# Expert preparation moved into the last attention block, with a reordered attention part and a new last pass

### What is the reference?

```python
x = x + _layernorm(_L1_attn_ref(_layernorm(x), ...))   # layer 3: RWKV time mixing and channel mixing
x = x + _layernorm(_L1_ffn_ref(_layernorm(x), ...))    # layer 4: mixture of experts

# layer 3, inside: h = rmsnorm(x); k, v, r from h mixed with its shifted self
#   wkv = scan over time of (a + ekt*vt) / (b + ekt + 1e-8);  x = x + (r*wkv) @ W_out
#   h = rmsnorm(x); k2 = relu(xk @ W_key2)**2;  x + sigmoid(xr @ W_recept2) * (k2 @ W_value2)
# layer 4, inside: 8 experts, each token uses its best two
#   topv, topi = top_k(xt @ Wg.T, 2);  w = softmax(topv)
#   eo[e] = (silu(xt @ W1[e].T + b1[e]) * (xt @ W2[e].T + b2[e])) @ W3[e].T + b3[e]
#   out = sum over the two experts of w * eo
```

### What was edited?

- GpSimd's order in an attention block: the scatter of two blocks back follows the squares as a whole. It used to stand ahead of them in two pieces. Two semaphores and two `pos_i` tiles replace one each.
- ScalarE takes the root of the routing norm after the first key product, not the third; VectorE takes the shift that needs it just before a division.
- Bias, fill rows, tile tables, the first two experts and the first eight row loads are issued in the attention part's program block. Filler rows are 5 x 128 for each expert, written before block 7 is scattered; that scatter waits for all of them.
- An expert's six weight pieces lie side by side in DRAM and on the chip, so that one transfer loads them.
- The last pass has a buffer for each of the eight blocks; a partition holds consecutive tokens; ScalarE does the scaling.

```diff
 # GpSimd, attention part
-            for i in range(NBLK + 2):
-                if 1 <= i <= NBLK:
+            for i in range(NBLK):
+                if i >= 1:
                     residual_add(i - 1)
-                if i >= 2:
-                    scatter(i - 2, range(0, 6))
-                if i < NBLK:
-                    h2_step(i)
-                    mix_r_low(i)
-                if i >= 2:
-                    scatter(i - 2, range(6, 2 * TPB))
-                if i < NBLK:
-                    squares_low(i)
+                h2_step(i)
+                mix_r_low(i)
...
+                squares_low(i)
                 if i >= 2:
+                    scatter(i - 2)
+            residual_add(NBLK - 1)
+            scatter(NBLK - 2)
+            pool.wait_ge(e_filled, 16 * (1 + EXP * (BLK // P + 1)))
+            scatter(NBLK - 1)
 # ScalarE, attention part
-                    if past_one and m == 2:
+                    if past_one and m == 0:
                         xr_root(i - 1)
 # SyncE, attention part
+            sp.wait_ge(c_wo, 2 * NBLK)
+            for e in range(FIRST):
+                sp.dma_start(experts[:, e, :].bitcast(fp32), expert_w[:, e * EW:(e + 1) * EW]).then_inc(e_w_first, 16)
+            sp.dma_start(rowc[:, :], rowc_in).then_inc(e_rowc, 16)
+            store(NBLK - 2)
+            sp.wait_ge(e_zero, 1)
...
+            sp.wait_ge(e_fill, 1)
+            sp.dma_start(routed[EXP * REGION:, :], fill[:, :]).then_inc(e_filled, 16)
+            sp.wait_ge(e_free, 1)
+            for e in range(EXP):
+                free = sp.value_load(free_reg[0:1, e:e + 1], min_val=e * REGION, max_val=e * REGION + N_TOK - BLK)
+                for n in range(BLK // P + 1):
+                    sp.dma_start(routed[bass.ds(free + n * P, P), :], fill[:, :]).then_inc(e_filled, 16)
+            store(NBLK - 1)
...
+            sp.wait_ge(e_tab, 3)
+            for n in range(2):
+                sp.wait_ge(r_sc[n], 16 * 2 * TPB * (NBLK // 2))
+            for u in range(U):
+                row = sp.value_load(row_reg[0:1, u:u + 1], min_val=0, max_val=EXP * REGION)
+                sp.dma_start(rows4[u][:, :], routed[bass.ds(row, P), :]).then_inc(e_ld[u], 16)
 # VectorE, attention part
+                    scan_quotient(i + 1, 0, (lambda: xr_shift(i - 1)) if past_one else None)
+                elif past_one:
                     xr_shift(i - 1)
+                if i == NBLK - 1:
+                    expert_prep()
+                if i == NBLK:
+                    expert_bias()
...
+                    if i == NBLK - 1:
+                        dve.wait_ge(r_run, i)
+                        cp(free_reg[:, :], taken[0:1, :]).then_inc(e_free, 1)
                     positions(i - 1)
+            dve.wait_ge(r_run, NBLK)
+            expert_tables()
 # ScalarE, expert part
+            for e in range(FIRST, EXP):
+                act.dma_start(experts[:, e, :].bitcast(fp32), expert_w[:, e * EW:(e + 1) * EW]).then_inc(e_w_rest, 16)
             x_high(0, 0)
             x_high(1, 1)
-            act.wait_ge(e_rows_on, 1)
-            load_experts(act, FIRST, EXP, e_w_rest)
 # last pass: ScalarE
+            for b in range(NBLK):
+                act.wait_ge(f_v, b + 1)
+                fn(fr[b % 2][:, :], fv[b % 2][:, :], ACT.Sqrt).then_inc(f_r, 1)
+                act.wait_ge(f_s, b + 1)
+                for t in range(TPB):
+                    last = fn(fy[b][:, t, 0:D], fy[b][:, t, 0:D], ACT.Identity, scale=fr[b % 2][:, t:t + 1], bias=fs[b % 2][:, t:t + 1])
+                last.then_inc(f_on, 1)
 # last pass: SyncE
+            for b in range(NBLK):
+                sp.dma_start(fy[b][:, :, :].rearrange("p t d -> p (t d)"), own_rows(expert_out, b, 2)).then_inc(f_ld[b], 16)
+                sp.dma_start(fx[b][:, :, :].rearrange("p t d -> p (t d)"), own_rows(x3_dram, b)).then_inc(f_ld[b], 16)
+            for b in range(NBLK):
                 sp.wait_ge(f_done, b + 1)
+                sp.dma_start(own_rows(out, b), fx[b][:, :, :].rearrange("p t d -> p (t d)")).then_inc(f_st, 16)
 # last pass: VectorE
+            for b in range(NBLK):
+                rows_stats(b)
+                if b:
+                    rows_out(b - 1)
+                rows_shift(b)
+            rows_out(NBLK - 1)
```

More of the change, by code:

```diff
@@ L129, in build @@
         routed = nc.dram_tensor("routed_rows", [EXP * REGION + P, ROW], fp32, kind="Internal").ap()
+        shift_dram = nc.dram_tensor("x_after_mixing_shift", [N_TOK // P, P], fp32, kind="Internal").ap()
         expert_out = nc.dram_tensor("expert_rows", [2 * N_TOK + N_TILES * P, D], fp32, kind="Internal").ap()
[L133 to L136, removed]
+        HI, LO = DC * FF, DC * FF // 2
+        EW = 3 * (HI + LO)
+        expert_w = nc.dram_tensor("expert_weights", [P, EXP * EW], fp32, kind="Internal").ap()
+        expert_pieces = [(m_in, half * PIECE, n * HI + half * PIECE, 3 * HI + n * LO + half * PIECE // 2)
+                         for n, m_in in enumerate((m1_in, m2_in, m3_in)) for half in range(HI // PIECE)]
         ident = sb("ident", [P, P])
@@ L295, in split_expert @@
             def split_expert(e):
-                for k, (src, hi, lo, col) in enumerate(expert_pieces):
+                for k, (src, col, hi, lo) in enumerate(expert_pieces):
                     if not (isinstance(e, int) and e == 0 and k == 0):
@@ L820, in build @@
         w_out = [sb(f"w_out_{s}", [P, DC, D], fp32r) for s in ("hi", "lo")]
+        y_rms = sb("y_rms", [P, TPB, D])
+        EXT = BLK + 2
+        hT = [sb(f"hT_{s}", [P, DC, EXT], fp32r) for s in ("hi", "lo")]
         w_r2 = [sb(f"w_r2_{s}", [P, DC, D], fp32r) for s in ("hi", "lo")]
@@ L861, in build @@
         gap, e_gap, gate0, gate1 = (sb(n, [P, TPB]) for n in ("gap", "e_gap", "gate0", "gate1"))
-        pos_f, pos_i = sb("pos_f", [P, 2 * TPB]), sb("pos_i", [P, 2 * TPB], i32)
+        pos_f, pos_i = sb("pos_f", [P, 2 * TPB]), [sb(f"pos_i{n}", [P, 2 * TPB], i32) for n in range(2)]
+        ek2, e_r = sb("ek2", [P, DC, 2, BLK]), sb("e_r", [P, DC, BLK])
+        ekn = sb("ekn", [P, 1 + DC, BLK])
+        st_a, st_b = sb("st_a", [P, DC, EXT]), sb("st_b", [P, DC, EXT])
+        rw = [sb(f"rw_{s}", [P, DC, BLK], fp32r) for s in ("hi", "lo")]
         stage = {}
@@ L870, in build @@
         fold = [sb(f"fold_{n}", [P, DC * D], at=place["o3"] + n * 4 * DC * D) for n in range(2)]
+        FIRST = 2
+        experts = sb("experts", [P, EXP, EW], fp32r, at=shared_from)
+        assert shared_from + FIRST * EW * 4 <= place["w_r2_hi"]
+        STRIP = 32
+        BIAS = [(0, FF), (FF, FF), (2 * FF, D)]
+        U = 8
+        after_scan, cursor[0] = cursor[0], place["ek2"]
+        biases, rowc = sb("biases", [P, FF], bf16), sb("rowc", [P, 1 + PARTS])
+        row_expert = sb("row_expert", [P, P])
+        fill, fill_i = sb("fill", [P, ROW]), sb("fill_i", [P, 1], i32)
+        tile_no, tile_no_i = sb("tile_no", [P, N_TILES]), sb("tile_no_i", [P, N_TILES], i32)
+        ends = sb("ends", [P, EXP])
+        past = sb("past", [P, N_TILES, EXP])
+        expert_of, start_of, row_of = (sb(n, [P, N_TILES]) for n in ("expert_of", "start_of", "row_of"))
+        expert_reg, row_reg = sb("expert_reg", [1, N_TILES], i32), sb("row_reg", [1, N_TILES], i32)
+        free_reg = sb("free_reg", [1, EXP], i32)
+        rows4 = [sb(f"rows{n}", [P, ROW]) for n in range(U)]
+        tile_row = sb("tile_row", [P, N_TILES])
+        wait_for, need_reg = sb("wait_for", [P, N_TILES]), sb("need_reg", [1, N_TILES], i32)
+        bias_f, bias_p = sb("bias_f", [P, FF]), sb("bias_p", [P, FF], bf16)
+        count, ones8 = sb("count", [P, EXP]), sb("ones8", [P, EXP])
+        valid = sb("valid", [P, N_TILES])
+        shift_t = sb("shift_t", [N_TOK // P, P])
+        early_end = cursor[0]
+        assert early_end <= after_scan
+        cursor[0] = after_scan
         later_weights = (("out", w_out), ("k2", w_k2), ("r2", w_r2), ("v2", w_v2))
@@ L901, in build @@
         c_steps, c_dve_on, r_pool_on = sem("c_vector_steps"), sem("c_vector_goes_on"), sem("r_pool_goes_on")
+        e_bias, e_rowc, e_prep, e_shs = sem("e_bias_loaded"), sem("e_rowc_loaded"), sem("e_prep_steps"), sem("e_shift_stored")
+        e_iota, e_zero, e_fill, e_free = sem("e_iotas"), sem("e_bias_zeroed"), sem("e_fill_ready"), sem("e_free_rows_known")
+        e_tab, e_filled, e_sht, e_shc, e_shr = (sem("e_tables"), sem("e_filled"), sem("e_shift_transposed"), sem("e_shift_copied"),
+                                                sem("e_shift_ready"))
+        e_w_first = nc.alloc_semaphore("e_first_experts_loaded")
+        e_ld = [nc.alloc_semaphore(f"e_rows_loaded{n}") for n in range(U)]
         r_iota, r_wg = sem("r_iotas"), sem("r_gate_loaded")
@@ L905, in build @@
         r_dv, r_ex, r_m, r_rank = sem("r_gap"), sem("r_exp"), sem("r_chosen"), sem("r_rank_product")
-        r_run, r_pos, r_sc = sem("r_ranks_read"), sem("r_positions"), sem("r_scattered")
```

(165 more changed lines are left out.)

153 lines of the change are left out of this document (40 added, 113 removed).

### Where does the old version spend its time?

One profiled execution on the slowest core, in us unless ns is written; L12 is line 12 of the kernel. 1 busy time (PEld: TensorE's weight loads), 2 busy tenths in 40 slices (PEclk: granted clock), 3 DMA queues, 4 the chain that ended last, 5 costly groups with the idle time before them and its releaser, 6 DMA issues. The chain is left out here.

```text
span 1889.8 us, 27397 instructions
## 1 busy us (share of the span) xinstructions
PE 1559.9 (83%) x8340; PEld 1244.6 (66%) x8377; DVE 1238.1 (66%) x3022; ACT 811.4 (43%) x1285; POOL 505.7 (27%) x427
## 2 busy tenths in 40 slices
PE   2598989899999999945998988886509999999930
PEld 1487878787777778844887887776506666666620
DVE  7556665666666666437777988877325666666658
ACT  4444444444444444223675666755403333333310
POOL 0111212121212131213445454555311111111121
PEclk8799999999999999976999999998759999999975
DMA  7110212020303030211001100000048111111146
GB/s 281 37 49 30 80 30 80 13 97 2 107 3 108 2 108 2 96 72 58 1 23 46 40 25 27 35 35 35 34 169 344 49 48 50 48 48 49 38 159 211
DMA packets 73411, 130.73 MB, mean 69 GB/s; under 512 B 7641, under 2 KB 48881, under 8 KB 70945
## 3 DMA queue, kind: packets, MB, share of 16 engines
q1 hardware_dynamic: 65856, 96.29, 15.1%
q0 software_dynamic: 6528, 17.97, 2.6%
q10 hardware_dynamic: 864, 14.16, 1.8%
HBM read 77.77 MB, written 50.61 MB: 68 GB/s over the span
## 5 line engine op out<-in xcount | busy, mean ns | idle before, releaser
L421 PE MATMUL bank<-ha_hi,h1w 128*128 128x512 f32 x512 | 200.7, 392 | 8.3 <-DVE ha_lo L709 7.1
L421 PE MATMUL bank<-hb_lo,h2w 128*128 128x512 f32 x512 | 199.4, 390 | 1.1 <-issue 1.1
L421 PE MATMUL bank<-hb_hi,h2w 128*128 128x512 f32 x512 | 199.8, 390 | 0.0
L421 PE MATMUL bank<-ha_lo,h1w 128*128 128x512 f32 x512 | 199.4, 389 | 0.0
L558 ACT ACTIVATE f<-bank,vecs 128x512 f32<-128x512 f32 x128 | 87.4, 689 | 231.4 <-PE bank L421 223.5
L1783 POOL DMA_INDIRECT expert_rows<-y,dest_i x72 | 69.3, 962 | 363.1 <-ACT y L1911 363.1
L1831 PE MATMUL bank<-m_hi,xT_hi 128*128 x288 | 164.3, 570 | 0.0
L352 POOL TENSOR_SCALAR o<-o,mv,r2a 128x256 f32<-128x256 f32 x32 | 40.7, 1285 | 388.9 <-ACT r2a L526 388.9
L421 PE MATMUL bank<-yt_hi,w 128*128 128x512 f32 x256 | 107.2, 419 | 41.3 <-issue 34.0
L1894 ACT ACTIVATE xT_hi<-bank 128x256 fp32r<-128x256 f32 x72 | 27.6, 384 | 229.1 <-PE bank L1805 229.1
L421 PEld LDWEIGHTS bank<-ha_hi,h1w 128*128 128x128 f32 x512 | 96.1, 188 | 31.0 <-DVE ha_lo L709 9.8
(11 more groups left out here) (396 smaller groups left out, 4555.3 us busy)
## 6 DMA issues: line engine op xcount, KB each, us to landing
piece<-in_m_dram SPq DMA_DIRECT2D x48, 256.0 KB, 2.7
expert_w_hi<-piece_hi SPq DMA_DIRECT2D x48, 256.0 KB, 2.0
rows<-routed_rows SPq DMA_DIRECT2D x72, 130.0 KB, 2.0
m_hi<-expert_w_hi ACTq DMA_DIRECT2D x3, 3072.0 KB, 22.2
fy<-expert_rows SPq DMA_DIRECT2D x8, 1024.0 KB, 6.6
expert_w_lo<-piece_lo SPq DMA_DIRECT2D x48, 128.0 KB, 2.0
m_lo<-expert_w_lo ACTq DMA_DIRECT2D x3, 1536.0 KB, 26.1
xa<-in_x_dram SPq DMA_DIRECT2D x8, 512.0 KB, 5.6
```

The costliest lines, as they stand in the source:

```text
L421: last = mm(dst[:, :], a, y, start=n == 0, stop=n == 2 * n_k - 1)
```

### How long did it take before?

| what | before |
|---|---|
| median of 3 runs | 1898.65 us (1896.86 to 1899.35) |
| profiled execution, its own time | 1891.62 us |
| span of the profile | 1889.8 us |
| PE busy | 1559.9 us (83%) |
| DVE busy | 1238.1 us (66%) |
| ACT busy | 811.4 us (43%) |
| POOL busy | 505.7 us (27%) |
| first load of the last pass issued at | 1819.29 us |

### What was expected?

Each stretch had its own bound: TensorE in attention, the path from last scatters to TensorE's first work at the hand-over, loading in the last pass. Gains 11 + 7 + 20 = 38 us gave 1860 us, 8 in 10 between 1843 and 1878.

### Faster or slower?

Run time went down by 2.3%.

The changed kernel takes 1853.83 us (median of 4 runs, 1849.41 to 1857.96) against 1898.25 us before; the ratio is 0.9766 with a 95% interval of 0.9742 to 0.979. The profiled execution took 1854.08 us, its span is 1852.3 us. Before, the same two were 1891.62 and 1889.8 us, so the profiles differ by 37.5 us and the medians by 44.4: the profiled execution of the kernel before was 6.6 us faster than its median.

What follows compares the result with a forecast made beforehand.

Steps and rivals of the forecast that it cites:

- Attention: Attention blocks: scatters moved behind the squares shorten TensorE's wait for k_lo by about 2 us in six blocks; gain 11 us.
- Hand-over: From attention to experts: TensorE's first work 27 us after the last scatters begin, not 42.8; 16 saved, net gain 7 us.
- the fills: Hand-over: last scatters wait for 41 fills, 0.7 us each, 28 us in all, ending some 9 us past the old start.
- Last pass: Last pass, 70 us long: scaling on ScalarE and every block loaded at once; gain 20 us.
- loading binds: Last pass: loading 8 x 1.5 MB at 360 to 380 GB/s takes 34 us, then about 16 us for last block and stores.
- The strongest way to slower: Hand-over: 41 fills cost 1.9 us each in a full queue, losing 42 us; the time ends at 1910 us; slower 0.04.

### Why was the prediction right?

The forecast was 1860 us, 38 us faster, in the range 1843 to 1878; 1853.83 us was measured. **The main cause of the gain is the attention part, 22.0 us shorter, and in it the new place of GpSimd's scatters, 18.3 us of that:** with them alone put back ahead of the squares, the stage took 493.5 us instead of 475.3 and the kernel 1868.6 us. The last pass (14.9 us) and the hand-over to the experts (12.2 us) give the rest. The stage ahead of all this was 11.2 us longer in the two profiles that are compared, and 7 us longer on average over all profiles with the new weight store.

That the sum came so close is partly luck. Attention and hand-over gave 16 us more than forecast, the last pass 5 us less, and the stage ahead, for which nothing was forecast, took 11.2 us back: 37.5 us between the two profiles, where the forecast had 38.

- *Attention, forecast 11 us, measured 22.0.* The mechanism was right: two scatters stood between GpSimd and the k_lo (the low part of the squares) that TensorE waits for. What was mis-sized is the worth of that wait, taken as its length alone. TensorE came back from 4.1 us of standing at 0.50 of its clock. With the late k_lo kept and the wait filled by twelve useless products, the clock stayed at 1.00 and the stage shrank from 493.5 to 486.3 us, so 7.3 us were the clock's. From there to the changed kernel's 475.3 us it is 11.0 us, as much as was forecast for the wait itself. The remaining 3.7 us (497.2 to 493.5) most likely belong to the earlier root and shift, which the forecast left out; put back alone, beside the new order of scatters, these cost 7.0 us. They held up `chosen`, VectorE's mask of the chosen experts, for which TensorE waited 6.3 us in five waits instead of 0.9.
- *Hand-over, forecast 7 us, measured 12.2.* Taking preparation off the path was to bring TensorE's first work from 42.8 to 27 us behind the start of the last scatters; it came after 22.9. The first expert product moved from 46.9 to 29.6 us, so 17.3 us were saved, and 16 were forecast. That residual_add would wait for eight scatters more and put positions back by 5 us was right (4.7 us measured). The mis-sized term is the fills. Forecast at 0.7 us an issue, they took 0.69, but they were to end 9 us past the old start of the scatters. Measured from the last k_lo, the scatters began only 5.1 us later (35.4 us instead of 30.3), and 4.7 of that are the positions: the fills ran beside the tail of the last block, and the scatters began 1.3 us behind the positions, where 0.8 us had lain between them before. These readings are from the two timelines; no run undid the early preparation alone.
- *Last pass, forecast 20 us, measured 14.9.* The failed step is "loading binds". Loading took 33 us, 34 were forecast, mostly at 393 to 447 GB/s. But VectorE began block 7 nine microseconds after GpSimd had added its two rows. With the scaling put back on VectorE alone the pass took 63.0 us instead of 55.6: VectorE sets its end. The other 7.5 us of the gain go with the eight buffers and the new order of rows, which no run took apart. VectorE was late because its small operations stood beside GpSimd's additions (the last section has the rows): two of them took 13.6 us in eight blocks, where 0.17 us each would be 2.7. Freed of GpSimd, VectorE needed 3.6 us a block, less than the 3.8 us or so at which loaded blocks came. By these numbers loading would have bound without those waits; that is an estimate, and no run tried it.
- *Nothing was forecast for the expert weights' record, the six pieces of an expert side by side.* With the six pieces apart again the kernel took 1865.8 us: with small pieces, six load issues held ScalarE for 21 us ahead of its first copy of rows, where six loads of one record each need 3.3. In the changed order that matters, since these issues now stand ahead of the first rows.
- The strongest way to slower, 41 fills at 1.9 us each, did not occur: an issue took 0.69 us.

### What carries over to other kernels?

A wait of the engine that binds is worth more than its length if its clock is lower after the wait: look at the granted clock of the stretch after each regular wait, and test its price by filling the wait with useless work. Slow issues of an engine that also serves others (scatters here, loads on ScalarE there) belong behind what the others wait for. Work put into the tail of a stage overlaps with what delays that stage anyway: place its start and its end on the timeline before charging for it. Before calling an engine fast enough, look at how long its small operations take while others work.

### What did the runs show of the hardware?

In the last pass a VectorE operation on 128x4 values took 1.72 us, ten times its 0.17, where GpSimd was adding. The timeline of the changed kernel:

```profile
1806.72 2.34 POOL L1864 TENSOR_TENSOR fy<-fy 128x1024 f32<-128x1024 f32 x1 [1.43 <-DMA fx<-x_after_mixing]
...
1807.36 1.72 DVE L2087 TENSOR_SCALAR fv<-fmv 128x4 f32<-128x4 f32 x1
...
1835.81 0.17 DVE L2087 TENSOR_SCALAR fv<-fmv 128x4 f32<-128x4 f32 x1
```

It ended at 1809.08 us, GpSimd's addition at 1809.06; once GpSimd was done, the same operation took 0.17 us. All eight blocks together, for two such operations (busy us, then mean ns):

```profile
L2087 DVE TENSOR_SCALAR fv<-fmv 128x4 f32<-128x4 f32 x8 | 8.0, 1006 | 0.3
L2093 DVE TENSOR_TENSOR fs<-fs,shift_own 128x4 f32<-128x4 f32 x8 | 5.6, 703 | 0.3
```

The Trainium skill, "SBUF — State Buffer", section "SBUF: two separate sides", says that GpSimd and certain VectorE operations lock one pair of ports for a whole instruction and that the loser waits it out; the timeline agrees. Moving the scaling to ScalarE did not remove such waits, it moved them to other operations. With the scaling alone put back on VectorE, these two took 4.6 and 1.3 us in all, but the eight last additions of 128x1024 values took 16.0 us instead of 9.6.

An issue on ScalarE's queue is not of fixed cost either: with an expert's pieces apart in DRAM, loads of 4 KB or 2 KB of each of six experts for each partition took 3.5 to 6.3 us each once the first two were under way, against 3.32 us for all six loads of one 18 KB record for each partition.
